# FFN loop of a two-layer block on one core: quantised rows cast to bf16 on VectorE and transposed by DMA instead of TensorE

## The chip, the core and the metric

The kernel runs on one core of a Trainium2 chip, as one program. A core has five engines that run their own instruction queues and meet through semaphores: TensorE (PE, with its weight loads shown as PEld), VectorE (DVE), ScalarE (ACT), GpSimd (POOL) and SyncE (SP), which here only issues DMAs. Data lies in device memory, in on-chip memory of 128 partitions, and in eight accumulator banks of 128 x 512 float32, named `bank` in the rows. The metric is the device time of one execution in microseconds. Before the change it is 1358.5 us, the median of three runs (1355.78, 1358.5, 1359.34).

## The reference

The input x is 8 x 256 x 512 in float32, 2048 rows of 512, processed as 16 tiles of 128 rows. Four sublayers follow each other, each on the layer norm of x and added to x with a gate: an mLSTM attention, a feed-forward network with quantised weights and activations, a cross attention, and a linear layer whose weight is assembled from bit planes. The change is in the second:

```python
def activation_quant(x):
    scale = 127.0 / jnp.clip(jnp.max(jnp.abs(x), axis=-1, keepdims=True), EPS, None)
    return jnp.clip(jnp.round(x * scale), -128, 127) / scale

def bitlinear(x, w):
    xn = rmsnorm(x)
    xq = xn + jax.lax.stop_gradient(activation_quant(xn) - xn)
    wq = w + jax.lax.stop_gradient(weight_quant(w) - w)
    return jnp.einsum('bsi,oi->bso', xq, wq)
h = jax.nn.silu(bitlinear(x, w1)) * bitlinear(x, w2)      # w1, w2: 2048 x 512
return bitlinear(h, w3)                                   # w3: 512 x 2048
```

The quantised activations are whole numbers from -127 to 127 and the quantised weights are -1, 0 or 1, so that bf16 holds both exactly.

## The kernel before

The program has four phases, one for each sublayer. The change is in `phase2`, from about 346 us to about 602 us of the profiled execution. It goes over 16 tiles of 128 rows.

For tile n the row block is normalised (statistics on VectorE, the centring and the powers on GpSimd, `norm`), its absolute maximum is taken on VectorE (`scale`), and ScalarE writes the rounded numbers plus a large constant ROUND into `y` (`y_round`). The addition of the constant does the rounding. TensorE transposes `y`, four blocks of 128 x 128, into a bank (`x_turn`), and ScalarE subtracts the constant on the way out and writes `xqT` in bf16 (`x_evac`).

The hidden row of 2048 is made in four slices k of 512. TensorE's `up` makes two products for each slice (lines 1507 and 1511, four matmuls each). ScalarE's `silu` (line 1414) reads the first one, VectorE's `product` multiplies it with the second (line 1191) and takes the slice's maximum (line 1193), and ScalarE's `square` (line 1419) sums the squares. These results use two banks and two `sil` buffers in turn.

When all four slices of tile n are there, in the next tile's turn, VectorE makes the sum and the maximum of the row (`h_sums`), GpSimd the normalisation (`h_norm`, line 1336 its last instruction), VectorE the quantising scale (`h_scale`), and ScalarE rounds the four slices in place (`h_round`, line 1425). TensorE transposes the sixteen blocks of `h` through two banks called `ring` (`h_turn`, line 1519), and ScalarE and VectorE empty them in turn into `hT` in bf16 (`h_evac`, lines 1429 and 1215). One tile later TensorE multiplies `hT` with w3 (`down`, line 1527, 16 matmuls), and VectorE adds the result to x (`residual`, line 1220).

Beside this, the phase prepares the fourth sublayer's weight: SyncE loads bit planes (`load_planes`), ScalarE takes their tanh once in each tile, and GpSimd sums them (`sum_planes`, whose first instruction is line 1342).

Each engine works strictly in the order of its own code. VectorE's order for tile n is: `h_sums` of n-1, `statistics` of n+2, `h_scale` of n-1, `dequantise` of n+1, product 0, `residual` of n-2, product 1, `h_evac`, `scale` of n+2, product 2, `h_evac`, product 3. ScalarE's is: silu 0, four `h_round` of n-1, square 0, silu 1, `x_evac`, `h_evac`, square 1, silu 2, `y_round` of n+2, `h_evac`, square 2, silu 3, square 3, `plane_tanh`. TensorE's is: up 0, `down` of n-2, up 1, `x_turn` of n+1, half of `h_turn`, up 2, the other half, up 3. Tiles 0 and 1 and tiles 14 and 15 are written out, and the others are a loop of two tiles on every engine.

The weights arrive transposed from device memory, by ten DMA transposes on SyncE's queue (lines 1130 and 1132), each of 512 x 512 in bf16, behind eleven small loads of constants and bit planes. Tile 0 needs slice k of w1 and w2 for its slice k. Slice 0 (`w_first`) was loaded in the phase before.

Of the kernel before, what the change touches and what calls it, by code (L numbers as in the profile page):

```python
# [1055 lines left out]
def phase2(core):  # L1056
# [3 lines left out]
    with ExitStack() as ph:  # L1060
# [3 lines left out]
        def w_up(g, k):  # L1064
# [12 lines left out]
        xc, y = sb("f_xc", [P, E]), sb("f_y", [P, E])  # L1077
        xqT = sb("f_xqT", [P, 2, EC, P], BF16)
        sil = sb("f_sil", [P, 2, SL])
        junk = sb("f_junk", [P, 2, SL])  # L1080
        h = sb("f_h", [P, 2, FF])
        hT = sb("f_hT", [P, FC, P], BF16)
# [10 lines left out]
        psA, psB, ring, psO, psX = core.bank[0:4:2], core.bank[1:4:2], core.bank[4:6], core.bank[6], core.bank[7]  # L1093
        names = ("chain h_chain hmax fence pool_chain pool_h_chain pool_fence mv xc r2 cq sab y x_tr x_ev a_mm b_mm sil h sq "
                 "hs rb c3 yh h_tr ev_act ev_dve o_mm res stored staged plane_in0 plane_in1 plane_th plane_sub plane_chain plane_sum plane_out fence_sp "
# [8 lines left out]
        def _(sp):  # L1104
# [7 lines left out]
            def turn_n(n):  # L1112
                sp.wait_ge(s["res"], n + 1)
                fence(sp, s["fence_sp"])
                sp.dma_start(core.x_d[bass.ds(n, 1), :, :].rearrange("a p e -> p (a e)"), x_tile(n)).then_inc(s["stored"], 16)
                sp.wait_ge(s["stored"], 16 * (n + 1))
                fence(sp, s["fence_sp"])


            for i, name in enumerate(("L1_ffn_exps", "L1_ffn_bexps", "L1_ffn_mask_weight")):  # L1120
# [12 lines left out]
            for g in range(NKV):  # L1133
                sp.dma_start(wq_place(core.pool32)[:, :, g * GD:(g + 1) * GD],
                             t["L1_xattn_Wq"].rearrange("(c p) n -> p c n", p=P)[:, :, g * GD:(g + 1) * GD]).then_inc(s["staged"], 16)
            for g in range(2):
                load_wo(core, sp, g).then_inc(s["staged"], 16)

            def turn_i(i):
                for p in range(2):  # L1140
                    sp.wait_ge(s["plane_sub"], 2 * i + p + 1)
                    fence(sp, s["fence_sp"])
                    load_planes(2 * i + 2 + p, p)
                    turn_n(2 * i + p)

            turn_i(0)
            sp.wait_ge(s["bias_made"], 1)
            sp.dma_start(core.gb_d.rearrange("(p c) -> p c", c=EC), br[:]).then_inc(s["bias_out"], 16)
            with sp.Fori(1, NT // 2 - 1) as i:
                turn_i(i)  # L1150
            turn_n(NT - 2)
            sp.wait_ge(s["plane_sum"], NT)
            sp.dma_start(core.wsum_d, wsum[:]).then_inc(s["plane_out"], 16)
            turn_n(NT - 1)
            sp.wait_ge(s["plane_out"], 16)
# [4 lines left out]
        def _(dve):  # L1160
# [52 lines left out]
            def h_evac(n, f):  # L1213
                dve.wait_ge(s["h_tr"], 4 * n + f + 1)
                dve.tensor_scalar(hT[:, 4 * f:4 * f + 4, :], ring[1][:].rearrange("p (c n) -> p c n", c=4), -ROUND, None,
                                  ALU.add).then_inc(s["ev_dve"], 1)
# [6 lines left out]
            def body(n, p, down, prev, nxt, norm):  # L1223
# [17 lines left out]
                if prev is not None:  # L1241
                    h_evac(prev, 3)
# [38 lines left out]
            dequantise(0, 0)  # L1281
            statistics(1)
# [3 lines left out]
            body(0, 0, None, None, 1, 2)  # L1286
            body(1, 1, None, 0, 2, 3)
# [1030 lines left out]
```

## Time and profile before

| What | Value |
|---|---|
| Runs, median of 3 | 1358.5 us |
| Profiled execution, its own time | 1361.28 us |
| Span of that execution in the trace | 1359.6 us |
| TensorE busy in the span | 1228.4 us (90%) |
| VectorE busy | 923.7 us (68%) |
| ScalarE busy | 772.3 us (57%) |
| GpSimd busy | 618.1 us (45%) |
| Granted TensorE clock, mean | 0.974 |

The profiled execution took 1.7 us more than its span in the trace, and 2.8 us more than the median of the runs. Busy time is the sum of an engine's instructions. TensorE's matmuls are pipelined, so its busy time overstates how hard it works. An engine that is busy most of the time need not be the one that sets the end.

### The profile page before, as it was taken

Reading aid. Unit: us, or ns where it says so; the run is one execution under the profiler, and the core shown is the slowest. Engines: PE = TensorE matmul, PEld = TensorE weight load, DVE = VectorE, ACT = ScalarE, POOL = GpSimd, SP = SyncE. Lnnn points to the kernel's source line nnn. Section 1 sums busy time; section 2 is a strip of 40 time slices with the busy share of each in tenths; the row PEclk is TensorE's granted clock in tenths of the full one; section 3 lists DMA queues with packets and bytes.
Section 4 is the critical chain, followed back from the end, with each engine's and each line's share of the span. In section 5 each row is a group of like instructions: output and inputs, shape, how many; then the busy total and the mean of one; then the engine's idle time right before and its main releaser. Section 6 shows DMA issues by size and latency. Waiting matters only on the chain. (4 is left out here: it accounts for less than half of the span.)

```text
span 1359.6 us, 23426 instructions
## 1 busy us (share of the span) xinstructions
PE 1228.4 (90%) x7370; PEld 968.2 (71%) x7370; DVE 923.7 (68%) x1850; ACT 772.3 (57%) x1800; POOL 618.1 (45%) x636
## 2 busy tenths in 40 slices
PE   3899999999589998956889999999999999999688
PEld 3788888888244454435678888888888888888466
DVE  6578888874567777637667666666665666675375
ACT  3687777764367777746555554554545545455221
POOL 4224788886456566423233343333333333333143
PEclk9899999999699999989999999999999999999989
DMA  6464354432771111120300101010010101000142
GB/s 185 153 223 166 125 168 152 155 132 78 153 258 54 62 46 54 62 91 18 109 24 26 53 1 54 23 54 23 15 51 10 54 23 54 23 16 8 44 144 107
DMA packets 79425, 110.63 MB, mean 81 GB/s; under 512 B 33793, under 2 KB 37889, under 8 KB 79105
## 3 DMA queue, kind: packets, MB, share of 16 engines
q1 hardware_dynamic: 79360, 109.82, 24.9%
q8 instruction: 35, 0.57, 0.2%
q14 instruction: 30, 0.24, 0.1%
HBM read 75.20 MB, written 28.31 MB: 76 GB/s over the span
## 5 line engine op out<-in xcount | busy, mean ns | idle before, releaser
L1905 ACT ACTIVATE pr<-bank,s_nbias,q_scale 128x256 f32<-128x256 f32 x256 | 141.2, 562 | 208.0 <-DVE s_nbias L1738 208.0
L1834 POOL TENSOR_TENSOR pr<-pr,p_rden 128x512 f32<-128x512 f32 x64 | 99.0, 1547 | 193.7 <-DVE p_rden L1742 193.7
L1830 POOL TENSOR_TENSOR q_scale<-q_me,neg_half 128x4 f32<-128x4 f32 x64 | 64.7, 1012 | 121.6 <-DVE q_me L1721 121.6
L1750 DVE TENSOR_TENSOR pT_lo<-bank,pT_hi 128x512 fp32r<-128x512 f32 x128 | 82.3, 685 | 50.9 <-ACT pT_hi L1914 49.1
L1823 POOL TENSOR_TENSOR q_sq<-q_raw 128x512 f32<-128x512 f32 x64 | 67.1, 1049 | 105.7 <-ACT q_raw L1893 105.7
L438 DVE SCALAR_TENSOR_TENSOR D<-bank,D 128x384 f32<-128x384 f32 x128 | 70.2, 553 | 65.7 <-PE bank L961 57.4
L1742 DVE RECIPROCAL p_rden<-p_den 128x4 f32<-128x4 f32 x64 | 11.4, 178 | 152.2 <-ACT pr L1905 152.2
L1966 PE MATMUL bank<-wo_hi,oT_hi 128*128 128x512 f32 x256 | 102.8, 401 | 9.3 <-DVE wo_lo L1687 7.1
L1966 PE MATMUL bank<-wq_hi,a_xT_hi 128*128 128x512 f32 x256 | 106.5, 416 | 1.7 <-DVE a_xT_lo L1706 1.7
L1966 PE MATMUL bank<-wo_hi,oT_lo 128*128 128x512 f32 x256 | 101.8, 398 | 0.0
L1966 PE MATMUL bank<-wo_lo,oT_hi 128*128 128x512 f32 x256 | 101.8, 398 | 0.0
L1966 PE MATMUL bank<-wq_hi,a_xT_lo 128*128 128x512 f32 x256 | 101.6, 397 | 0.0
L1966 PE MATMUL bank<-pool_r,a_xT_hi 128*128 128x512 f32 x256 | 101.2, 396 | 0.0
L887 PE MATMUL bank<-pool_r,cT_hi 128*128 128x512 f32 x256 | 92.7, 425 | 2.3 <-DVE l_abs L395 2.3
L633 POOL TENSOR_SCALAR_AFFINE_SELECT D<-D 128x512 f32<-128x512 f32 x64 | 43.0, 672 | 100.6 <-ACT D L758 100.2
L1893 ACT ACTIVATE q_raw<-bank 128x512 f32<-128x512 f32 x64 | 38.3, 599 | 86.7 <-PE bank L1966 86.7
L1732 DVE TENSOR_REDUCE s_nmax<-bank 128x2 f32<-128x512 f32 x128 | 82.0, 682 | 0.0
L1966 PE MATMUL bank<-k_hi,qT_hi 128*128 128x256 f32 x256 | 77.1, 301 | 1.5 <-DVE qT_lo L1725 1.5
L2011 PE MATMUL bank<-ident,pr 128*128 128x128 f32 x512 | 66.7, 273 | 8.8 <-DVE pr L1744 8.3
L626 POOL TENSOR_SCALAR w_stage_int<-w_stage 128x1024 bf16<-128x1024 f32 x24 | 71.2, 2973 | 6.0 <-DVE w_stage L494 6.0
L2011 PEld LDWEIGHTS bank<-ident,pr 128*128 128x128 f32 x512 | 58.8, 140 | 20.0 <-DVE pr L1744 10.6
L1966 PE MATMUL bank<-k_hi,qT_lo 128*128 128x256 f32 x256 | 72.3, 282 | 0.0
(291 smaller groups left out, 3805.1 us busy)
## 6 DMA issues: line engine op xcount, KB each, us to landing
w_stage<-in_L_ffn_w SPq DMA_DIRECT2D x48, 512.0 KB, 3.9
w_int_scratch<-w_stage_int SPq DMA_DIRECT2D x24, 256.0 KB, 2.3
x_res<-in_x SPq DMA_DIRECT2D x8, 512.0 KB, 6.0
ctx_in<-in_ctx SPq DMA_DIRECT2D x8, 512.0 KB, 5.4
kT_scratch<-kT_out SPq DMA_DIRECT2D x8, 512.0 KB, 3.6
v_scratch<-v_out SPq DMA_DIRECT2D x8, 512.0 KB, 4.8
planes<-in_L_ffn_pweight SPq DMA_DIRECT2D x16, 256.0 KB, 2.8
planes<-in_L_ffn_nweight SPq DMA_DIRECT2D x16, 256.0 KB, 3.0
```

The lines of the kernel that those rows point to most:

```text
L438: dve.scalar_tensor_tensor(out=d, in0=psS[i][:, 0:BLK], scalar=DH ** -0.5, in1=d, op0=ALU.mult, op1=ALU.mult).then_inc(s["C_rdy"], 1)
L626: pool.tensor_scalar(w_int[c % 2], w_buf[(NC + c) % 3], -ROUND, None, ALU.add).then_inc(s["w_int"], 1)
L633: pool.affine_select(out=d, in_=d, compare_op=ALU.is_ge, fill=0.0, base=0, pattern=[[0, 4], [1, P]], channel_multiplier=-1).then_inc(s["D_ ...
L887: mm = pe.matmul(out, *passes[k], start=(k == 0), stop=(k == len(passes) - 1))
L1732: last = dve.tensor_reduce(nmax[:, 2 * j:2 * j + 2], psS[j][:].rearrange("p (h t) -> p h t", h=2), AX.X, ALU.max, negate=True)
L1750: dve.tensor_tensor(pT_lo[:, j, :], psP[j][:], pT_hi[:, j, :].bitcast(F32), ALU.subtract).then_inc(s["p_lo"], 1)
L1823: pool.tensor_tensor(q_sq[:], q_raw[:], q_raw[:], ALU.mult).then_inc(s["q_sq"], 1)
L1830: pool.tensor_tensor(q_scale[:, p, :], q_me[:], core.neg_half[:, 0:GH], ALU.pow).then_inc(s["q_rs"], 1)
L1834: pool.tensor_tensor(pr[:, GH // 2:], pr[:, GH // 2:], rden[:, GH // 2:].unsqueeze(2).to_broadcast([P, GH // 2, S]), ALU.mult).then_inc(s[ ...
L1905: last = act.activation(pr[:, h, :], psS[h // 2][:, (h % 2) * S:(h % 2 + 1) * S], ACT.Exp, bias=nbias[:, h:h + 1], scale=q_scale[:, p, h:h ...
L1966: mm = pe.matmul(out, a_, b_, start=(start and k == 0), stop=(stop and k == n - 1))
L2011: mm = pe.transpose(psP[j][:, h * P:(h + 1) * P], pr[:, h, j * P:(j + 1) * P], core.ident[:])
```

## The change

`y` and `h` are no longer transposed on TensorE. VectorE subtracts the constant and writes bf16 (`y_cast` into `yq`, 128 x 512, and `h_cast` into `hq`, 128 x 2048), and SyncE issues one DMA transpose for each, from on-chip memory to on-chip memory (`x_turn`, `h_turn`). `x_evac`, both `h_evac` and TensorE's transposes go. `hT` has two buffers. `residual` moves on VectorE from behind product 0 to behind product 2, and `down` moves on TensorE from behind up 0 to behind up 2. SyncE no longer waits for each store of x. The loads of the third sublayer's weights are spread over tiles 2 to 7. The loops of VectorE, TensorE and SyncE are written out over all 16 tiles. ScalarE's squares write into `sil` in place of `junk`.

```diff
+            def x_turn(n):
+                sp.wait_ge(s["yq"], n + 1)
+                if n >= 2:
+                    sp.wait_ge(s["b_mm"], NSL * (n - 1))
+                sp.dma_start_transpose(xqT[:, n % 2], yq[:]).then_inc(s[f"xT{n % 2}"], 16)
+
+            x_turn(0)
             for i, name in enumerate(("L1_ffn_exps", "L1_ffn_bexps", "L1_ffn_mask_weight")):
...
             for k in range(1, NSL):
                 for g in range(2):
                     sp.dma_start_transpose(w_up(g, k), core.wq_d[g][k * SL:(k + 1) * SL, :]).then_inc(s[f"w_up{k}"], 16)
+                if k == 1:
+                    x_turn(1)
...
+            def h_turn(n, p):
+                sp.wait_ge(s["hq"], n + 1)
+                sp.dma_start_transpose(hT[:, p], hq[:]).then_inc(s[f"hT{p}"], 16)
+
+            x_turn(2)
+            for n in range(NT):
+                h_turn(n, n % 2)
+                if n + 2 < NT:
+                    sp.wait_ge(s["plane_sub"], n + 1)
+                    load_planes(n + 2, n % 2)
...
+                if n >= 1:
+                    turn_n(n - 1)
+                if 2 <= n < NKV + 4:
+                    stage_weights(n - 2)
+                if n + 3 < NT:
+                    x_turn(n + 3)
...
+            def y_cast(n):
+                dve.wait_ge(s["y"], n + 1)
+                if n >= 1:
+                    dve.wait_ge(s[f"xT{(n - 1) % 2}"], 16 * ((n - 1) // 2 + 1))
+                dve.tensor_scalar(yq[:], y[:], -ROUND, None, ALU.add).then_inc(s["yq"], 1)
+
+            def h_cast(n, p):
+                dve.wait_ge(s["yh"], NSL * (n + 1))
+                if n >= 1:
+                    dve.wait_ge(s[f"hT{1 - p}"], 16 * ((n - 1) // 2 + 1))
+                dve.tensor_scalar(hq[:], h[:, p, :], -ROUND, None, ALU.add).then_inc(s["hq"], 1)
...
                 product(n, p, 0)
-                if down is not None:
-                    residual(down, p)
                 product(n, p, 1)
                 if prev is not None:
-                    h_evac(prev, 1)
+                    h_cast(prev, 1 - p)
                 if norm is not None:
                     scale(norm)
                 product(n, p, 2)
-                if prev is not None:
-                    h_evac(prev, 3)
+                if norm is not None:
+                    y_cast(norm)
+                if down is not None:
+                    residual(down, p)
                 product(n, p, 3)
...
             scale(0)
             dequantise(0, 0)
+            y_cast(0)
             statistics(1)
```

SyncE's queue at the start of the phase, before. `b_vec` and `b_pb` are constants, `planes` the bit planes, `w1T` and `w3T` the weights:

```order
L1121 DMA b_vec<-in_L_ffn_exps 128x4
...
L1125 DMA b_pb<-in_L_ffn_nbias 128x16
...
L1109 DMA planes<-in_L_ffn_nweight 128x512
L1130 DMA_TRANSPOSE w1T<-w_int_scratch 128x4x512 x6
L1132 DMA_TRANSPOSE w3T<-w_int_scratch 128x4x512 x4
```

And with the change (`f_yq` is the cast row block, `f_xqT` its transposed form):

```order
L1123 DMA_TRANSPOSE f_xqT<-f_yq 128x4x128
L1127 DMA b_vec<-in_L_ffn_exps 128x4
...
L1131 DMA b_pb<-in_L_ffn_nbias 128x16
...
L1110 DMA planes<-in_L_ffn_nweight 128x512
L1136 DMA_TRANSPOSE w1T<-w_int_scratch 128x4x512 x2
L1123 DMA_TRANSPOSE f_xqT<-f_yq 128x4x128
L1136 DMA_TRANSPOSE w1T<-w_int_scratch 128x4x512 x4
L1140 DMA_TRANSPOSE w3T<-w_int_scratch 128x4x512 x4
```

The transpose of the first row block now stands ahead of the eleven loads and of all weights, and that of the second one ahead of the last four of w1 and w2.

VectorE's queue through one tile of the loop before, from product 0 to product 3. Line 1191 is a product, line 1220 the residual, line 1215 an `h_evac`, line 1174 the first instruction of `scale`:

```order
L1191 TENSOR_TENSOR f_h<-f_sil,bank 128x512
L1193 TENSOR_REDUCE f_hmax<-f_h 128x1
...
L1220 SCALAR_TENSOR_TENSOR x_res<-bank,f_out_s,x_res 128x512
...
L1191 TENSOR_TENSOR f_h<-f_sil,bank 128x512
L1193 TENSOR_REDUCE f_hmax<-f_h 128x1
...
L1215 TENSOR_SCALAR f_hT<-bank 128x512
...
L1174 TENSOR_REDUCE f_amax<-f_xc 128x1
...
L1191 TENSOR_TENSOR f_h<-f_sil,bank 128x512
L1193 TENSOR_REDUCE f_hmax<-f_h 128x1
...
L1215 TENSOR_SCALAR f_hT<-bank 128x512
...
L1191 TENSOR_TENSOR f_h<-f_sil,bank 128x512
```

And with the change, where `f_hq` and `f_yq` are the casts:

```order
L1210 TENSOR_TENSOR f_h<-f_sil,bank 128x512
L1212 TENSOR_REDUCE f_hmax<-f_h 128x1
L1210 TENSOR_TENSOR f_h<-f_sil,bank 128x512
L1212 TENSOR_REDUCE f_hmax<-f_h 128x1
L1244 TENSOR_SCALAR f_hq<-f_h 128x2048
L1193 TENSOR_REDUCE f_amax<-f_xc 128x1
...
L1210 TENSOR_TENSOR f_h<-f_sil,bank 128x512
L1212 TENSOR_REDUCE f_hmax<-f_h 128x1
L1237 TENSOR_SCALAR f_yq<-f_y 128x512
L1248 SCALAR_TENSOR_TENSOR x_res<-bank,f_out_s,x_res 128x512
L1210 TENSOR_TENSOR f_h<-f_sil,bank 128x512
```

The two evacuations have become a cast of 2048 elements between products 1 and 2 and one of 512 between products 2 and 3, and the residual has moved to stand between products 2 and 3 too.

## Rows read from the trace of the kernel before

**Rows 1.** Busy time by engine, tiles 2 to 13: us and (instructions); then clock, DMA share
```profile
400.00:575.00 175.00, 160.59 (x843) 84.68 (x843) 129.20 (x306) 130.79 (x261) 103.33 (x179) 1.00 0.17 57
```

**Rows 2.** Waits, 345 to 625 us: waiter <- releaser, total us, times, longest
```profile
DVE f_h L1191 <- ACT f_sil L1414: 25.9, 27, 1.7
PE bank L1519 <- ACT f_hT L1429: 11.0, 15, 1.1
```

**Rows 3.** Timeline of one steady tile: start us, us, engine, line, out<-in [idle before <-releaser]
```profile
446.49 0.69 DVE L1191 TENSOR_TENSOR f_h<-f_sil,bank 128x512 f32<-128x512 f32 x1 [0.50 <-ACT f_sil L1414]
446.81 3.62 PE L1527 MATMUL bank<-w3T,f_hT 128*128 128x512 bf16 x16
...
451.07 2.56 ACT L1425 ACTIVATE f_h<-f_h,f_c 128x512 f32<-128x512 f32 x4 [1.61 <-DVE f_c L1209]
...
451.37 0.68 DVE L1191 TENSOR_TENSOR f_h<-f_sil,bank 128x512 f32<-128x512 f32 x1
...
452.69 0.74 DVE L1220 SCALAR_TENSOR_TENSOR x_res<-bank,f_out_s,x_res 128x512 f32 x1
...
454.15 0.67 ACT L1414 ACTIVATE f_sil<-bank,f_sa 128x512 f32<-128x512 f32 x1
...
454.85 0.69 DVE L1191 TENSOR_TENSOR f_h<-f_sil,bank 128x512 f32<-128x512 f32 x1 [1.42 <-ACT f_sil L1414]
...
455.42 1.28 POOL L1342 TENSOR_TENSOR planes<-planes 128x512 f32<-128x512 f32 x1
...
456.17 0.68 DVE L1215 TENSOR_SCALAR f_hT<-bank 128x512 bf16<-128x512 f32 x1
...
456.77 0.68 DVE L1174 TENSOR_REDUCE f_amax<-f_xc 128x1 f32<-128x512 f32 x1
...
458.10 0.69 DVE L1191 TENSOR_TENSOR f_h<-f_sil,bank 128x512 f32<-128x512 f32 x1
...
460.60 0.69 DVE L1191 TENSOR_TENSOR f_h<-f_sil,bank 128x512 f32<-128x512 f32 x1 [0.50 <-ACT f_sil L1414]
```

**Rows 4.** Instructions of line 494: duration min/median/max ns, first and last start us
```profile
L494 DVE TENSOR_SCALAR w_stage<-w_stage x24: 683/690/1134, 133.3 to 306.4; 128x1024 f32<-128x1024 f32 x24
```

**Rows 5.** The same view of line 421
```profile
L421 DVE CAST mid<-resid x8: 280/280/282, 36.0 to 301.9; 16x256 bf16<-16x256 f32 x8
```

**Rows 6.** Timeline at 350 us: a GpSimd and a VectorE instruction
```profile
350.40 1.04 POOL L1317 TENSOR_TENSOR f_xc<-f_xc,f_rstd 128x512 f32<-128x512 f32 x1 [0.18 <-POOL f_xc L1315]
...
350.52 0.95 DVE L1261 TENSOR_SCALAR h_ve<-h_vr 128x32 f32<-128x32 f32 x1
```

**Rows 7.** Instructions of line 1702, in the stage that follows
```profile
L1702 DVE TENSOR_SCALAR a_xln<-a_x,a_mv,a_rstd x16: 546/1266/1267, 609.7 to 1214.2; 128x512 f32<-128x512 f32 x16
```

**Rows 8.** SyncE's queue, timeline of the start of the stage
```profile
346.72 0.34 SPq L1121 DMA_DIRECT2D b_vec<-in_L_ffn_exps  x1
...
351.85 15.72 SPq L1130 DMA_TRANSPOSE w1T<-w_int_scratch  x6
```

**Rows 9.** Instructions of line 1130, and issue to landing in us
```profile
L1130 SPq DMA_TRANSPOSE w1T<-w_int_scratch x6: 1943/2424/3951, 351.9 to 365.2; - x6
...
DMA to landing us min/median/max: 4.6/5.2/6.5
```

**Rows 10.** Timeline of tile 0: first quantised row block, arrival of the last weights
```profile
353.75 0.72 ACT L1402 ACTIVATE f_y<-f_xc,f_cq 128x512 f32<-128x512 f32 x1 [1.75 <-DVE f_cq L1179]
...
370.26 1.89 PE L1507 MATMUL bank<-w1T,f_xqT 128*128 128x512 bf16 x4 [1.52 <-DMA w1T<-w_int_scratch]
...
371.94 1.88 PE L1511 MATMUL bank<-w1T,f_xqT 128*128 128x512 bf16 x4
...
373.93 0.69 DVE L1191 TENSOR_TENSOR f_h<-f_sil,bank 128x512 f32<-128x512 f32 x1 [0.80 <-PE bank L1511]
```

**Rows 11.** Timeline of the end of the stage, tile 15
```profile
590.03 2.56 ACT L1425 ACTIVATE f_h<-f_h,f_c 128x512 f32<-128x512 f32 x4 [2.25 <-DVE f_c L1209]
...
596.03 5.03 PE L1527 MATMUL bank<-w3T,f_hT 128*128 128x512 bf16 x16 [0.88 <-DVE f_hT L1215]
```

More of the change, by code:

```diff
@@ L1136, in _ @@
[L1136 to L1148, printed above, removed]
@@ L1149, in _, with stage_weights @@
-            with sp.Fori(1, NT // 2 - 1) as i:
-                turn_i(i)
-            turn_n(NT - 2)
+            def stage_weights(k):
+                if k < NKV:
+                    cols = slice(k * GD, (k + 1) * GD)
+                    sp.dma_start(wq_place(core.pool32)[:, :, cols], t["L1_xattn_Wq"].rearrange("(c p) n -> p c n", p=P)[:, :, cols]
+                                 ).then_inc(s["staged"], 16)
+                else:
+                    load_wo(core, sp, k - NKV).then_inc(s["staged"], 16)
@@ L1285, in _ @@
             last_add()
-            body(0, 0, None, None, 1, 2)
-            body(1, 1, None, 0, 2, 3)
-            with dve.Fori(1, NT // 2 - 1) as i:
-                body(2 * i, 0, 2 * i - 2, 2 * i - 1, 2 * i + 1, 2 * i + 2)
-                body(2 * i + 1, 1, 2 * i - 1, 2 * i, 2 * i + 2, 2 * i + 3)
-            body(NT - 2, 0, NT - 4, NT - 3, NT - 1, None)
-            body(NT - 1, 1, NT - 3, NT - 2, None, None)
+            y_cast(1)
+            for n in range(NT):
+                body(n, n % 2, n - 2 if n >= 2 else None, n - 1 if n >= 1 else None, n + 1 if n + 1 < NT else None,
+                     n + 2 if n + 2 < NT else None)
             h_sums(NT - 1, 1)
             h_scale(NT - 1, 1)
+            h_cast(NT - 1, 1)
             residual(NT - 2, 0)
-            for f in (1, 3):
-                h_evac(NT - 1, f)
             residual(NT - 1, 1)
@@ L1400, in y_round @@
                 act.wait_ge(s["cq"], n + 1)
[L1401 removed]
+                act.wait_ge(s["yq"], n)
                 act.activation(y[:], xc[:], ACT.Copy, scale=cq[:], bias=ROUND).then_inc(s["y"], 1)
[L1404 to L1407 removed]
             def silu(n, p, k):
@@ L1442, in body @@
                 silu(n, p, 1)
-                if nxt is not None:
-                    x_evac(nxt, 1 - p)
-                if prev is not None:
-                    h_evac(prev, 0)
                 square(n, p, 1)
@@ L1450, in body @@
                     y_round(norm)
-                if prev is not None:
-                    h_evac(prev, 2)
                 square(n, p, 2)
@@ L1486, in _ @@
                 h_round(NT - 1, 1, q)
-            for f in (0, 2):
-                h_evac(NT - 1, f)
         @block.tensor
         def _(pe):
-            def x_turn(n):
-                pe.wait_ge(s["y"], n + 1)
-                pe.wait_ge(s["x_ev"], n)
-                for c in range(EC):
-                    mm = pe.transpose(psX[:, c * P:(c + 1) * P], y[:, c * P:(c + 1) * P], core.ident[:])
-                mm.then_inc(s["x_tr"], 1)
             def up(n, p, k):
                 if k == 0:
-                    pe.wait_ge(s["x_ev"], n + 1)
+                    pe.wait_ge(s[f"xT{p}"], 16 * (n // 2 + 1))
                 if isinstance(n, int) and n == 0 and k > 0:
@@ L1512, in up, with body @@
                 mm.then_inc(s["b_mm"], 1)
[L1514 to L1520 removed]
             def down(n):
                 pe.wait_ge(s["res"], n)
[L1524 to L1525 removed]
+                pe.wait_ge(s[f"hT{n % 2}"], 16 * (n // 2 + 1))
                 for c in range(FC):
[L1527 removed]
+                    mm = pe.matmul(psO[:], hT[:, n % 2, c, :], w3T[:, c, :], start=(c == 0), stop=(c == FC - 1))
                 mm.then_inc(s["o_mm"], 1)
[L1530 removed]
+            def body(n, p, down_n):
                 up(n, p, 0)
+                up(n, p, 1)
+                up(n, p, 2)
                 if down_n is not None:
                     down(down_n)
[L1534 to L1552 removed]
+                up(n, p, 3)
+            for n in range(NT):
+                if n == 2:
+                    pe.wait_ge(s["w_down"], 16 * NSL)
+                body(n, n % 2, n - 2 if n >= 2 else None)
             down(NT - 2)
[L1554 removed]
             down(NT - 1)
```

66 lines of the change are left out of this document (11 added, 55 removed).

## The prediction

> **What bounds the kernel now.** I read the page's table of busy time first, then the stretches of this phase, the waits, and last the timeline of one tile. TensorE is busy 160.6 us of the 175 us in which tiles 2 to 13 run, at full clock, and the other three engines 103 to 131 us [rows 1]. That looks like a loop bound by TensorE, which is what the change would relieve. The waits say otherwise. Of VectorE's waits ahead of its products, 25.9 us are for ScalarE's silu, and TensorE's own waits ahead of its transposes (11.0 us) are for ScalarE to empty a bank [rows 2]. TensorE waits for the others, not they for it.
>
> The timeline of one tile shows the loop as four steps from product to product on VectorE [rows 3]: product 3 at 446.49, product 0 at 451.37, product 1 at 454.85, product 2 at 458.10, product 3 of the next tile at 460.60. The tile takes 14.11 us, and each step has its own limit.
> - 3 to 0, 4.88 us: last square, row sums on VectorE, `h_norm` on GpSimd, scale on VectorE.
> - 0 to 1, 3.48 us: ScalarE rounds four slices (451.07, 2.56 us), squares, makes silu 1 at 454.15. The residual at 452.69 lies in VectorE's idle time.
> - 1 to 2, 3.25 us: VectorE alone. Product and maximum end at 456.17, `h_evac` takes its place until 456.77, `scale` until 458.10, with no wait.
> - 2 to 3, 2.50 us: ScalarE again (y_round, `h_evac`, square, silu).
>
> TensorE stands in none of the four.
>
> **Steps 3 to 0 and 0 to 1: no change.** Both go through instructions that stay as they are. Taking 20 transposes off TensorE shortens nothing there. `down` moves behind up 2. It can start about 1.6 us after product 0 (0.7 for the product that frees the bank, then four matmuls), takes 3.6 us [rows 3] and is done near 5.2 us, up 3 near 6.9. In the new order the residual needs `down` at 9.4 us and product 3 needs up 3 at 10.0 (sums below), so TensorE has 3 to 4 us to spare.
>
> **Step 1 to 2: +0.97 us.** The evacuation goes and the cast of 2048 elements comes. 1024 float32 elements from on-chip memory to on-chip memory take 0.69 us [rows 4], 256 elements written as bf16 take 0.28 us [rows 5]. That is 0.53 ns an element and 0.14 us besides, so 2048 take 1.24 us. Start to start is 0.08 us less than the duration (456.17 to 456.77 for 0.68 us, rows 3), so 1.16 in place of 0.60: +0.56.
>
> Then GpSimd. A VectorE instruction of 32 elements that began at 350.52 took 0.95 us and ended with GpSimd's at 351.44 [rows 6]. A 512-element one takes 0.55 us at the least and 1.27 in the median, in a stage where GpSimd is working [rows 7]. Against that, line 494 with 1024 elements has its median at its minimum [rows 4]. The cast would start at 456.17, while GpSimd's instruction of 455.42 runs to 456.70 [rows 3]. If it waits, its 1.09 us of elements end at about 457.82 and not at 457.41: +0.41. I take the wait, since GpSimd's instruction of 455.42 is a TENSOR_TENSOR of 512 elements, as the one in rows 6. The ends are 0, and +1.5 if GpSimd's next instruction also goes first.
>
> The Trainium skill ("SBUF — State Buffer", section "SBUF: two separate sides") says that VectorE and GpSimd share a port pair as an exclusive lock which the first to start holds for its whole instruction. By that rule line 494 should wait as often as line 1702, which its median does not show. By the rule the wait costs the 0.41, by line 494's median it costs nothing.
>
> **Step 2 to 3: -0.18 us.** VectorE now has product and maximum (1.32 us, 454.85 to 456.17), the cast of 512 elements (0.28 + 256 x 0.53 ns = 0.42, start to start 0.34) and the residual (0.74, start to start 0.66): 2.32 us in place of 2.50. ScalarE, rid of one evacuation, no longer sets it. The residual had cost nothing where it was.
>
> A tile becomes 14.11 + 0.97 - 0.18 = 14.90 us, +0.79. Twelve tiles (2 to 13) give +9.5. Tile 1 has a cast but no residual, about +0.5. Tiles 14 and 15 have no `scale`, and there ScalarE and VectorE balance, about 0. Loop: **+10.0 us**.
>
> **The DMA transposes.** No row shows one that reads on-chip memory. The nearest are those of the weights: 512 x 512, the same 512 KB as `hq`, occupy the queue 2.42 us and land 5.2 us after issue [rows 9]. `hq` is cast by 6.4 us after product 0 of tile n+1, and `down` needs it 1.6 us after product 0 of tile n+2, 10.1 us later, so 5.2 us is covered. The change adds two waits to VectorE: `h_cast` for the landing of the last `hT`, with `scale` and product 2 queued behind it, and `y_cast` for that of the last `xqT`, with the residual and product 3 behind it. The first transfer is issued a whole tile before (13 us), the second behind the former tile's residual, so some 13 us before as well: both have 8 us to spare. SyncE then has about 2.6 + 0.8 us of transposes and 1.2 us of other issues in 14.9. I take 2.6 and 5.2 for `hq` and 0.8 of queue for `yq`, with the bounds 0.3 (a plain issue, rows 8) and 2.6 of queue, and 2.5 to 10 us for `hq` to land, since nothing here excludes half or twice the row's value.
>
> **Start of the phase: +9.9 us.** SyncE's queue begins at 346.72, and its first weight transpose is issued at 351.85, after 5.13 us of loads [rows 8]. Now the first entry is the transpose of the row block, which waits for the cast. `y` is ready at 353.75 + 0.72 = 354.47 [rows 10], the cast ends at 354.9, and the whole queue stands until then. Then 0.1 + 0.8 + 5.13, so the first weight transpose is issued at 360.9, 9.1 us later than before. The row block of tile 1 adds 0.8 ahead of the last weights. These decide the end of tile 0: TensorE waits for them until 370.26 and product 3 follows at 373.93 [rows 10]. All else in tile 0 has that time as cover. With the bounds of the queue time 8.9 to 13.5.
>
> **End of the phase: +4.9 us.** Rounding ends at 590.03 + 2.56 = 592.59, `down` starts at 596.03 and takes 5.03 us, to 601.06 [rows 11]. With the change: cast to 593.85, landing at 599.1. TensorE has then been idle since `down` of tile 14, and 4 matmuls at the lower clock level, 1.2 GHz, start 1.68 us apart from the next 4 (370.26 to 371.94, rows 10), so sixteen take 6.9 us: 606.0. Bounds +2 to +10.
>
> **Sum.** 10.0 + 9.9 + 4.9 = 24.8 us on the profiled execution's 1361.3 (span 1359.6 and 1.7 around it), so 1386.1. That execution is 2.8 us over the median of the runs, so against the median it is 1358.5 + 24.8 = **1383 us**, 1.8% slower.
>
> **Rivals.**
> 1. *TensorE is the bound after all* (faster). For it: 160.6 of 175 us busy. Its 48 products take 48 x 0.22 = 10.6 us of the 14.11 (0.22 from the sixteen in 3.62 us, rows 3), so up to 3.5 us a tile of transposes and waits for empty banks would go. Twelve tiles give -42, and with start and end +15 the time is 1331. It decides from the point where a product on VectorE waits for a bank and not for `f_sil`. Against it: no product in rows 3 does.
> 2. *Transposes from on-chip memory are several times slower.* They are hidden until SyncE's work for a tile passes 14.9 us, which is at 10.9 us for `hq`, 4.2 times the row's 2.6. At eight times it is 21 + 5.2 + 1.2 = 27.4 us a tile, +13.3 x 14 = +186, and with start and end some +35: 1580. For it: no row shows the form. Against it: size and type are those of rows 9.
> The Trainium skill ("VectorE: DVE Perf Modes", section "The three transpose paths") gives 1.309 us for a DMA transpose of 128 x 128 against 0.390 on TensorE. As an estimate from that page, twenty of them one by one are 26 us a tile, close to this rival. Rows 9 have sixteen such blocks in 2.42 us of queue, so the rows do not show them one by one.
> 3. *TensorE's clock falls in the loop.* It now works 48 x 0.22 = 10.6 us of 14.9, with its longest slack between up 1 and up 2. In tile 0 it ran at 1.2 GHz after such waits [rows 10]. A stretch of it is covered by the 3 to 4 us above. A whole loop of it is 48 x 0.42 = 20.2 us a tile, +6.1 x 14 = +85, so 1458.
> 4. *The late start is absorbed.* If tile 0 didn't wait for the weights, and the cast not for GpSimd, the loop would give +5 and the end +5: 1368. Against it: TensorE waits for exactly these weights [rows 10].
>
> **Chances.** The forecast, with or without the GpSimd wait, 0.70. Rival 2 0.09, rival 3 0.08, rival 1 0.05, rival 4 0.05, and 0.03 that gains and losses cancel. The low end is the loop without the wait (+4), start +8.9 and end +2, less a few: 1371. The high end is the wait at twice its price, start +13.5 and end +10, and something of rival 3: 1403. A measurement of this kernel tells about 0.3% from no change. Faster 0.05, same 0.03, slower 0.92.
>
> **What would show it.** In the profile with the change: product to product 4.9, 3.5, 4.2 and 2.3 us; the cast of `hq` at 1.2 us alone or 1.6 beside GpSimd; TensorE waiting for the last weights until about 380, and product 3 of tile 0 near 384; rounding of tile 15 near 610 and its `down` 6.5 us behind the rounding's end, with 16 matmuls in 6.9 us. It is wrong if TensorE's waits in the loop are for `hT` (rival 2), if the granted clock between tiles 2 and 13 is below 1 and products wait for TensorE (rival 3), or if step 3 to 0 is shorter than 4.7 us (rival 1).

## The result, and the profile with the change

| | Before | With the change |
|---|---|---|
| Runs, median (lowest to highest), 4 each | 1357.8 us (1355.8 to 1359.3) | 1378.4 us (1377.7 to 1379.0) |
| Ratio of the two, 95% interval | | 1.0152 (1.0135 to 1.0170) |
| Profiled execution, its own time | 1361.3 us | 1379.0 us |
| Span in the trace | 1359.6 us | 1376.4 us |
| TensorE busy | 1228.4 us | 1201.9 us |
| VectorE, ScalarE, GpSimd busy | 923.7, 772.3, 618.1 us | 928.2, 750.8, 628.9 us |

The change makes the kernel 1.5% slower: +20.6 us between the medians, where +24.8 was forecast (from 1358.5 us, the median of the first three runs of before). TensorE has 26 us less to do, and the kernel has got nothing for it.

First the stretch of [rows 1], in the profile with the change. The columns are the stretch, its length, busy time and instructions of TensorE, of its weight loads, of VectorE, ScalarE and GpSimd, then the granted clock, the DMA engines' share, and GB/s:

```profile
400.00:575.00 175.00, 135.09 (x560) 53.40 (x572) 131.30 (x298) 109.05 (x215) 113.19 (x176) 0.96 0.56 133
```

TensorE went from 160.6 to 135.1 us and ScalarE from 130.8 to 109.1. VectorE, whose row decides step 1 to 2, went up by 2.1. The DMA engines' share rose from 0.17 to 0.56, in part because the next sublayer's weights are now loaded in this stretch. Next the waits from 345 to 625 us, as in [rows 2] (who waited for what: total us, times, longest):

```profile
DVE f_h L1210 <- ACT f_sil L1434: 31.7, 16, 2.3
...
PE bank L1510 <- DVE f_h L1210: 29.2, 24, 3.4
...
PE bank L1506 <- ACT f_sil L1434: 20.9, 23, 1.7
...
PE bank L1517 <- DMA f_hT<-f_hq: 8.9, 2, 5.0
```

TensorE's freed time became waiting for VectorE and ScalarE. The two waits for the transposed h are both at the end of the phase. In the loop there is none.

The timeline of one steady tile with the change, as [rows 3] (start us, us, engine, line, output and input, idle time before it and what ended it):

```profile
455.10 0.68 DVE L1210 TENSOR_TENSOR f_h<-f_sil,bank 128x512 f32<-128x512 f32 x1
...
459.96 0.68 DVE L1210 TENSOR_TENSOR f_h<-f_sil,bank 128x512 f32<-128x512 f32 x1
...
463.43 0.69 DVE L1210 TENSOR_TENSOR f_h<-f_sil,bank 128x512 f32<-128x512 f32 x1 [2.08 <-ACT f_sil L1434]
...
464.01 1.28 POOL L1367 TENSOR_TENSOR planes<-planes 128x512 f32<-128x512 f32 x1
...
464.76 1.61 DVE L1244 TENSOR_SCALAR f_hq<-f_h 128x2048 bf16<-128x2048 f32 x1
...
465.36 1.90 POOL L1370 TENSOR_TENSOR planes<-planes,plane_w 128x512 f32<-128x512 f32 x1
...
467.57 0.68 DVE L1210 TENSOR_TENSOR f_h<-f_sil,bank 128x512 f32<-128x512 f32 x1
...
468.89 0.41 DVE L1237 TENSOR_SCALAR f_yq<-f_y 128x512 bf16<-128x512 f32 x1
...
469.22 0.74 DVE L1248 SCALAR_TENSOR_TENSOR x_res<-bank,f_out_s,x_res 128x512 f32<-128x512 f32 x1
...
469.88 0.68 DVE L1210 TENSOR_TENSOR f_h<-f_sil,bank 128x512 f32<-128x512 f32 x1
```

Line 1210 is the product. From product 3 (455.10) to product 3 (469.88) a tile takes 14.78 us. Its steps are 4.86, 3.47, 4.14 and 2.31 us, where they were 4.88, 3.48, 3.25 and 2.50. The casts are lines 1244 and 1237. Ahead of the h cast stands an idle time of 2.08 us that the cast does not use, because product 1 is queued ahead of it.

The start of the phase, beside [rows 8] and [rows 10]. SPq is SyncE's queue:

```profile
348.65 0.72 ACT L1427 ACTIVATE f_y<-f_xc,f_cq 128x512 f32<-128x512 f32 x1 [1.75 <-DVE f_cq L1198]
...
349.86 1.21 SPq L1123 DMA_TRANSPOSE f_xqT<-f_yq  x1
...
356.48 5.42 SPq L1136 DMA_TRANSPOSE w1T<-w_int_scratch  x2
...
361.95 1.48 SPq L1123 DMA_TRANSPOSE f_xqT<-f_yq  x1
...
363.47 9.42 SPq L1136 DMA_TRANSPOSE w1T<-w_int_scratch  x4
...
375.75 1.89 PE L1506 MATMUL bank<-w1T,f_xqT 128*128 128x512 bf16 x4 [1.04 <-DMA w1T<-w_int_scratch]
...
379.45 0.69 DVE L1210 TENSOR_TENSOR f_h<-f_sil,bank 128x512 f32<-128x512 f32 x1 [2.89 <-PE bank L1510]
```

The first weight transpose is issued 7.83 us after the first row block's rounding began, where it had been 1.90 us ahead of it. Product 3 of tile 0 comes 30.80 us after that rounding, where it came 20.18 after.

And the end of the phase, beside [rows 11]:

```profile
604.28 2.56 ACT L1445 ACTIVATE f_h<-f_h,f_c 128x512 f32<-128x512 f32 x4 [2.25 <-DVE f_c L1228]
...
606.87 1.23 DVE L1244 TENSOR_SCALAR f_hq<-f_h 128x2048 bf16<-128x2048 f32 x1 [2.44 <-ACT f_h L1445]
...
608.13 1.71 SPq L1153 DMA_TRANSPOSE f_hT<-f_hq  x1
...
612.52 5.29 PE L1517 MATMUL bank<-w3T,f_hT 128*128 128x512 bf16 x16 [5.01 <-DMA f_hT<-f_hq]
...
617.86 0.75 DVE L1248 SCALAR_TENSOR_TENSOR x_res<-bank,f_out_s,x_res 128x512 f32<-128x512 f32 x1 [9.10 <-PE bank L1517]
```

Cast, transfer and a slow last product stand one behind the other. From product 3 of tile 15 (599.63) to the last residual it is 18.23 us, where it was 15.72 (585.38 to 601.10).

| Stretch | Before, us | After, us | Difference | Forecast |
|---|---|---|---|---|
| Start: first y rounding to product 3 of tile 0 | 20.18 | 30.80 | +10.6 | +9.9 |
| Loop: from there to product 3 of tile 15 | 211.45 | 220.18 | +8.7 | +10.0 |
| End: from there to the last residual | 15.72 | 18.23 | +2.5 | +4.9 |

The forecast of 1383 us is 4.6 us above the median, and its range of 1371 to 1403 holds it. The three stretches make +21.8 us. The profiled executions differ by less, 17.7 us (their spans by 16.8), since the phase ahead is 5.1 us shorter in the second (353.75 to 348.65 us until the first rounding), though none of its code has changed. One of the experiments looks at that. What follows the phase is 758.5 us in both.

### The profile page after: what moved, and what is told of

Same layout as the page of the kernel before. It is cut to its first block and busy times, and to the rows that moved or that the text cites. A ratio compares the mean times of both kernels' runs of the same rounds, so it can differ in the third digit from the quotient of the medians.

```text
span 1376.4 us, 22250 instructions
## 1 busy us (share of the span) xinstructions
PE 1201.9 (87%) x7034; PEld 928.7 (67%) x7050; DVE 928.2 (67%) x1850; ACT 750.8 (55%) x1752; POOL 628.9 (46%) x636
## 5 line engine op out<-in xcount | busy, mean ns | idle before, releaser
L1506 PE MATMUL bank<-w1T,f_xqT 128*128 128x512 bf16 x187 | 52.3, 401 | 33.7 <-ACT f_sil L1434 20.9
L1510 PE MATMUL bank<-w1T,f_xqT 128*128 128x512 bf16 x189 | 56.5, 426 | 24.2 <-DVE f_h L1210 24.1
```

Source lines behind the costliest of these rows:

```text
L1510: mm = pe.matmul(psB[k % 2][:], xqT[:, p, c, :], w_up(1, k)[:, c, :], start=(c == 0), stop=(c == EC - 1))
```

## The experiments

Each ran beside the kernel before on the same chip. That kernel's median was 1357.8 us beside the change, and 1355.8 to 1356.6 beside the experiments, so a difference of some 2 us between medians of different groups says nothing; the ratio to before is the safer number. Five tests of the causes come first, each made alone on the kernel with the change (1378.4 us, 1.0152 of before).

**Is TensorE the bound? Twenty idle transposes a tile.** A function `turns` issues transposes of the identity into banks 4, 5 and 7, and nothing waits for them:

```diff
                 up(n, p, 1)
+                turns((2, 0, 1))
                 up(n, p, 2)
+                turns((0, 1))
```

> TensorE gets back as many fp32 128 by 128 transposes as the change took from it, 20 in a tile, of the identity into banks that nobody reads; nothing waits for them. Theory (TensorE is not the bound of the loop, so taking the transposes from it was worth nothing): tile 14.78 to 15.0, total 1377 to 1382. Rival 1 of the prediction (TensorE is the bound, its freed time is the gain): each tile grows by their 2.2 us and the total by about 31 us, to 1409.

Measured: 1377.7 us, 1.0156 of before (1.0139 to 1.0173), with a tile of 14.76 us. Two views of its profile, the page's first row and the stretch as above:

```profile
PE 1232.3 (90%) x7370; PEld 967.4 (70%) x7370; DVE 928.5 (67%) x1850; ACT 750.5 (55%) x1752; POOL 627.8 (46%) x636
...
400.00:575.00 175.00, 154.60 (x804) 78.55 (x805) 131.14 (x297) 109.39 (x215) 112.98 (x177) 1.00 0.57 133
```

TensorE is busy 30 us longer than without them, and the time is the same. Whoever sees 90% on the page and takes TensorE for the bound has here the answer: 30 us of its work cost nothing. The test was made on the changed kernel. That TensorE wasn't the bound before either is shown by the change itself, which took 26 us from it and left the steps 3 to 0 and 0 to 1 where they were. Rival 1 of the prediction falls. The granted clock of the stretch is 1.00 here and 0.96 with the change, so that dip costs a tile at most 0.02 us.

**The start: SyncE's order.** The first row block's transpose goes behind the eleven loads, the second behind the last weights of w1 and w2:

```diff
-            x_turn(0)
             for i, name in enumerate(("L1_ffn_exps", ...
...
             for p in range(2):
                 load_planes(p, p)
+            x_turn(0)
             for k in range(1, NSL):
...
-                if k == 1:
+                if k == NSL - 1:
                     x_turn(1)
```

> Only SyncE's order at the start of the FFN phase is changed: the first row block's DMA transpose stands behind the eleven small loads instead of ahead of them, and the second row block's behind the last pair of first-weight transposes. Theory (the start term is SyncE's queue): the eleven loads run before the first row block is rounded, the first w1T pair starts about 2.4 us after that rounding's start instead of 7.8, and the third pair, with no row-block transpose ahead of it, 7 us earlier; from the first rounding to product(0,3) 30.8 us becomes about 24, and the time falls by 5.5 to 7 us, to about 1372. Rival (the late start is absorbed later in the loop, or TensorE's cold clock sets the start): the stretch or the total stays within 1 us of the changed kernel's 1378.

Measured: 1371.4 us, 1.0117 (1.0100 to 1.0134). Its timeline of SyncE's queue and product 3 of tile 0:

```profile
350.09 0.72 ACT L1427 ACTIVATE f_y<-f_xc,f_cq 128x512 f32<-128x512 f32 x1 [1.75 <-DVE f_cq L1198]
...
351.29 1.21 SPq L1123 DMA_TRANSPOSE f_xqT<-f_yq  x1
352.54 13.35 SPq L1136 DMA_TRANSPOSE w1T<-w_int_scratch  x6
...
371.94 0.69 DVE L1210 TENSOR_TENSOR f_h<-f_sil,bank 128x512 f32<-128x512 f32 x1 [0.86 <-PE bank L1510]
```

The first weight transpose now comes 2.45 us after the rounding's start, as worked out. The stretch to product 3 takes 21.85 us, some 2 us less than the expected 24, and 8.95 less than with the change. The loop (219.99 us) and the end (18.2) are as they were. Between the medians it is 7.0 us. The profile with the change has the longest start of the five that were taken with that order of SyncE's queue: 30.80 us, and 28.99, 29.61, 28.49 and 30.45 in the tests of the cast, the residual, GpSimd and the idle transposes, none of which touches the start's order. Their mean is 29.67. With the new order it is 21.85 here and 21.35 to 21.75 in the four kernels below, so the order is worth about 8 us. The late start is the queue's order and is not absorbed: rival 4 falls as well.

**The loop: the cast in VectorE's idle time.**

```diff
                 product(n, p, 0)
-                product(n, p, 1)
                 if prev is not None:
                     h_cast(prev, 1 - p)
+                product(n, p, 1)
```

> One line of VectorE's order is moved: the cast of h to bf16 stands between product 0 and product 1 of the tile, where VectorE is idle for 2.1 us, instead of behind product 1. Theory (the loop's end is set by VectorE's row of instructions, the cast's 1.6 us in it): step 1 to 2 falls from 4.14 to about 2.7, step 0 to 1 grows from 3.47 to about 3.9 because the cast waits for the end of the rounding, the tile falls from 14.78 to about 13.8, and the time by 12 to 15 us to about 1365, so that of the 0.67 us that a tile gained over the kernel before nothing is left. Rival (TensorE is the bound): no change in the tile, 1378.

Measured: 1361.2 us, 1.0031 (1.0019 to 1.0044). One line moved takes back 17 us, more than the expected 12 to 15. One tile of it:

```profile
452.55 0.68 DVE L1210 TENSOR_TENSOR f_h<-f_sil,bank 128x512 f32<-128x512 f32 x1
...
454.07 1.04 POOL L1342 TENSOR_TENSOR f_xc<-f_xc,f_rstd 128x512 f32<-128x512 f32 x1 [0.18 <-POOL f_xc L1340]
...
454.83 1.36 DVE L1244 TENSOR_SCALAR f_hq<-f_h 128x2048 bf16<-128x2048 f32 x1 [0.89 <-ACT f_h L1445]
...
455.10 1.31 POOL L1343 TENSOR_SCALAR f_ms<-f_mv,f_rstd 128x1 f32<-128x1 f32 x1
...
456.12 0.68 DVE L1210 TENSOR_TENSOR f_h<-f_sil,bank 128x512 f32<-128x512 f32 x1
...
458.71 0.68 DVE L1210 TENSOR_TENSOR f_h<-f_sil,bank 128x512 f32<-128x512 f32 x1
...
461.02 0.68 DVE L1210 TENSOR_TENSOR f_h<-f_sil,bank 128x512 f32<-128x512 f32 x1
```

Steps 3.57, 2.60, 2.31 and 4.86: a tile of 13.34 us. The cast is still made, but it costs 0.10 us (step 0 to 1, 3.47 to 3.57) and no longer 1.5. That is 0.76 us a tile *less* than in the kernel before, whose evacuation stood in step 1 to 2 as well. The waste in the loop was the place, not the cast. My expectation put step 0 to 1 at 3.9, but the cast takes 1.36 us in this place and not 1.6. The loop shortens by 18.3 us in the trace (201.91 for 220.18).

**Does GpSimd stretch the cast?** Its four instructions on the bit planes are cut to a few columns, as in the first of them, so this kernel leaves out the sums of the bit planes:

```diff
-                pool.tensor_tensor(d, d, planes[:, p, 1, :], ALU.subtract)...
+                pool.tensor_tensor(d[:, 0:4], d[:, 0:4], planes[:, p, 1, 0:4], ALU.subtract)...
```

> The changed kernel with GpSimd's four bit-plane instructions of each tile shrunk from 128 to 512 columns to 1 to 4 columns; it leaves out the sums of the bit planes. Nothing else moves. Theory (the h cast takes 1.61 us in the loop and not the 1.22 us of the end of the phase because GpSimd's plane instructions stand beside it): the cast falls to 1.22, step 1 to 2 from 4.14 to 3.75, 0.4 us a tile, 5 to 6 us of the total, 1372.5. Rival (the cast's length in the loop comes from something else, ScalarE's or TensorE's reads beside it): the cast stays at 1.6 and the total at 1378.

Measured: 1374.3 us, 1.0131 (1.0113 to 1.0149). The group of the cast with the change, and in this kernel (duration ns min/median/max, first and last start us):

```profile
L1244 DVE TENSOR_SCALAR f_hq<-f_h x16: 1217/1604/1617, 389.1 to 606.9; 128x2048 bf16<-128x2048 f32 x16
```
```profile
L1244 DVE TENSOR_SCALAR f_hq<-f_h x16: 1215/1217/1227, 387.1 to 599.3; 128x2048 bf16<-128x2048 f32 x16
```

All sixteen casts take 1.22 us, step 1 to 2 is 3.75 us, and a tile is 14.39. The wait for GpSimd is there and is worth 0.39 us a tile. The loop is 5.5 us shorter (214.66), within the 5 to 6 that I expected, and the medians differ by 4.1.

**The residual's place.** Residual and `down` go back to where they were before the change:

```diff
                 product(n, p, 0)
+                if down is not None:
+                    residual(down, p)
                 product(n, p, 1)
...
                     y_cast(norm)
-                if down is not None:
-                    residual(down, p)
                 product(n, p, 3)
```

> The residual add goes back behind product 0 on VectorE and the down product behind the tile's first up product on TensorE, as in the kernel before; both casts stay where they are. Theory: step 2 to 3 is ScalarE's chain (sum of squares, then the sigmoid) with or without the residual, which ends 0.1 us ahead of it; the step falls from 2.31 to 2.05 at the most, 0 to 4 us of the total, 1374 to 1378. Rival (the moved residual is a large part of the loss in the loop): step 2 to 3 falls by the residual's whole 0.67 us, 9 us of the total, 1369.

Measured: 1377.5 us, 1.0164 (1.0147 to 1.0181). Between the medians that can't be told from nothing. The trace shows the size: step 2 to 3 is 2.05 and 2.14 us by turns, the loop 218.34 us, 1.8 less than with the change. The residual's new place costs about 0.2 us a tile, the rest of its 0.67 was hidden.

**All three moves together.**

> The three moves together: SyncE's order of the start (measured alone: 7 us less than the changed kernel), the early cast (alone: 17 us less), residual and down product back in their old places (alone: 1 us less). Theory (the three act on different stretches: the start, step 1 to 2, step 2 to 3): they add up, 1378.4 - 7 - 17 - 1 to 3 = 1351 to 1354, some 4 us below the kernel before. Rival (the early cast is bound by the down product on TensorE, which the third move now puts ahead of the up product that product 1 of the next steps waits for): more than 1358, no better than the early cast with the start's order less its 7 us.

Measured: 1348.0 us, 0.9939 (0.9922 to 0.9956): faster than the kernel before. Start 21.35 us, loop 198.12, end 18.73. Against the change the three stretches are 31.0 us shorter, where the moves alone had given 8.95, 18.3 and 1.8 in their own stretches, 29.1 in sum. For the phase as a whole the traces add up: from the first rounding to the last residual it is 9.2, 19.6 and 2.7 us shorter with the single moves, 31.4 in sum. The medians agree less well. The single moves gave 7.0, 17.2 and 0.9 us, 25.1 in sum, from which I expected 1351 to 1354, and the three together give 30.4. A ratio is known to about 2 us only, and where the rest of these 5 us comes from stays open.

**The end in halves.** The last cast and its transpose in two pieces, the last product behind them, and 16 idle transposes on TensorE in between:

```diff
+                    for g in range(2):
+                        sp.wait_ge(s["hq"], n + 1 + g)
+                        sp.dma_start_transpose(hT[:, 1, 8 * g:8 * g + 8], hq[:, 1024 * g:1024 * g + 1024]).then_inc(s[f"hT{1 - g}"], 16)
...
+            for g in range(2):
+                dve.wait_ge(s["yh"], NSL * (NT - 1) + 2 * g + 2)
+                dve.tensor_scalar(hq[:, 1024 * g:1024 * g + 1024], h[:, 1, 1024 * g:1024 * g + 1024], -ROUND, None, ALU.add)...
...
+            for c in range(16):
+                pe.transpose(core.bank[4][:, (c % 4) * P:(c % 4 + 1) * P], core.ident[:], core.ident[:])
```

> The three moves, and at the end of the phase the last tile's cast and its DMA transpose in two halves of 1024 columns, each as its roundings are done, the last down product in two halves behind them, and 16 small transposes of the identity on TensorE in the idle time ahead of it. Theory (the end is a chain of rounding 2.56, cast 1.23, landing 4.3, cold down product 5.3): the first half lands about 2 us earlier, the second half 0.5, the down product ends 1 to 3 us earlier, the more if TensorE is at full clock then; the total 1 to 4 us below that of the three moves alone. Rival (the two transposes go one behind the other and the second lands later than the whole did, the clock falls again anyway): 0 to +1 us.

Measured: 1344.2 us, 0.9916 (0.9896 to 0.9936), 3.9 us below the three moves alone. The two intervals overlap a little, and the trace shows where the gain is: the end takes 15.38 us, where it took 18.73:

```profile
571.99 2.56 ACT L1453 ACTIVATE f_h<-f_h,f_c 128x512 f32<-128x512 f32 x4 [2.26 <-DVE f_c L1233]
...
574.15 2.61 SPq L1162 DMA_TRANSPOSE f_hT<-f_hq  x2
...
577.54 5.14 PE L1547 MATMUL bank<-w3T,f_hT 128*128 128x512 bf16 x16 [4.47 <-DMA f_hT<-f_hq]
```

The last product starts 5.55 us after the rounding's start, where it started 8.24 after with the change. It still took 5.14 us, where it took 5.79 with the three moves alone. Of the 3.35 us that the end is shorter, 2.7 are the earlier start of the product, which comes from the halves. Whether the rest is owed to the idle transposes isn't shown.

**Keep TensorE busy up to the last product.** The same kernel again, and beside it one with 52 instead of 16 idle transposes. The edit is `range(16)` to `range(52)`.

> The three moves and the halves at the end a second time, beside the next kernel on the same chip: 1344 again, within 2 us.

> As the kernel with the halves at the end, but with 52 instead of 16 small transposes of the identity between the last two down products, so that TensorE is busy until the first half lands. Theory (the last down product takes 5.1 us instead of 3.6 because the granted clock stands at its lower level after 4.5 us of idleness): the product takes 3.6 to 4 us, the end comes 1 to 1.5 us earlier. Rival (the clock is lowered there anyway, or the transposes run past the landing): the product still takes 5.1 us or starts later, total the same or up to 1 us longer.

Measured: 1344.1 us, 0.9912 (0.9898 to 0.9926), for the first, and 1345.3 us, 0.9918 (0.9905 to 0.9932), for the second: no difference. The last product in either, with the granted clock (second to last but one column of the stretches) around it. First with 16 transposes, second run, then with 52:

```profile
573.43 1.91 PE L1542 MATMUL bank<-ident 128*128 128x128 f32 x16
...
578.07 3.61 PE L1547 MATMUL bank<-w3T,f_hT 128*128 128x512 bf16 x16 [2.73 <-DMA f_hT<-f_hq]
...
578.00:581.70 3.70, 3.61 (x16) 1.50 (x16) 0.00 (x0) 0.00 (x0) 0.00 (x0) 1.00 1.04 385
```
```profile
573.59 5.84 PE L1542 MATMUL bank<-ident 128*128 128x128 f32 x52
...
579.48 3.40 PE L1547 MATMUL bank<-w3T,f_hT 128*128 128x512 bf16 x15
```

With 52 the product ran at the upper level (granted clock 1.00 from 579.0 to 582.9), but the transposes ended at 579.43, 1.2 us later than the product could start by its sister's measure (3.37 us after the transfers' start at 574.87), and ate the gain. And the 16 transposes gave two answers: the same kernel had its last product in 5.14 us in one execution, at a granted clock of 0.50 (1.2 GHz) from 577.5 to 580, and in 3.61 us in another, at 1.00 (2.4 GHz). In the first TensorE had been idle 4.5 us ahead of it, in the second 2.7. The theory that its idleness decides agrees with these three last products, but not with the product of tile 14 just ahead of them. Behind 2.55 us of idle time it took 3.61 us in the first execution (from 567.71, clock 1.00), and behind 2.56 us it took 5.30 in the second (from 568.29, clock 0.50 from 570.0 to 571.2). The slow product of tile 14 is also why the same 16 transposes ended later in the second execution, and the idle time behind them was shorter. The length of the idle time just ahead doesn't decide alone, and what else does stays open.

**Why was the phase ahead shorter?** The kernel before, unchanged, once more.

> The kernel before, unchanged, profiled a second time. In its first profile the FFN phase began (the first row block's rounding) at 353.75, in the seven profiles of changed kernels between 347.90 and 350.09, though no code ahead of it differs. Theory (one execution's clock dips fall at another place): the second profile begins near 350, with the steps of the loop as they were (3.47, 3.25, 2.51, 4.87). Rival (the change really shortens the phase ahead, by where its buffers or loads lie): near 353.7 again.

Measured: one run of 1355.3 us. Its first rounding, and then the stretch that differs, in this profile and in the first one of before:

```profile
347.66 0.72 ACT L1402 ACTIVATE f_y<-f_xc,f_cq 128x512 f32<-128x512 f32 x1 [1.75 <-DVE f_cq L1179]
...
34.00:68.00 34.00, 30.84 (x243) 26.31 (x244) 21.00 (x44) 26.02 (x63) 8.75 (x10) 1.00 0.44 154
```
```profile
34.00:68.00 34.00, 29.20 (x208) 24.18 (x208) 19.55 (x41) 22.50 (x55) 7.98 (x9) 0.90 0.44 153
```

347.66 and not 353.75: the change has no part in it. TensorE did 243 matmuls in this stretch at a granted clock of 1.00, and 208 at 0.90 in the first profile. That the clock is the whole reason isn't shown. In this profile start, loop and end take 20.02, 211.24 and 15.96 us, so the three differences become 10.8, 8.9 and 2.3 us, 22.0 in sum. The medians show 20.6. With the mean of the five starts, 29.67 us, in place of the longest the sum is 20.9.

## Why the prediction was right, and where it missed

**What bounds the loop: right.** Behind product 3 of tile 0 and up to the last product of tile 14 no product on VectorE waits for a bank, and 320 idle transposes on TensorE cost nothing.

**Steps 3 to 0 and 0 to 1: right.** 4.86 and 3.47 us for 4.88 and 3.48.

**Step 1 to 2: +0.89 us, forecast +0.97.** The cast alone was put at 1.24 us from [rows 4, 5] and takes 1.22. Beside GpSimd it takes 1.61, as forecast. The mechanism can be read off the tile above. GpSimd's instruction of 464.01 ends at 465.29, and the cast that began at 464.76 ends at 466.37, which is 1.08 us after that. GpSimd's next, issued at 465.36, shows 1.90 us and not its usual 1.04: it ends 0.89 us after the cast. Each waits for the other to end and then does its own work. With the early cast it is the same: GpSimd ends at 455.11, the cast 1.08 us later, and GpSimd's 128 x 1 instruction of 455.10 shows 1.31 us where it takes 0.34 alone. By the Trainium skill ("SBUF — State Buffer", section "SBUF: two separate sides") GpSimd and a VectorE instruction in a 2-port perf mode share a port pair as an exclusive lock, which the first to start holds for its whole instruction. If the cast is such an instruction, these three pairs agree.

The prediction read from the median of line 494 [rows 4] that it doesn't wait. The median hides what the single instructions show. In 8 of its 24 instances it began while GpSimd's line 633 was under way, took 0.77 to 1.13 us in place of 0.69 and ended 0.54 or 0.55 us after GpSimd in each (0.87 us from 153.08, with line 633 from 152.77 to 153.41). In eight it had GpSimd idle beside it or began as GpSimd's instruction ended. In the other eight it began while GpSimd's line 626 was under way and still took 0.68 us (from 170.73, with line 626 from 169.75 to 172.53). Why it is spared beside line 626 stays open.

The 0.08 us by which the step is shorter than its sum: line 1193, the first of `scale`, follows 1.53 us after the cast's start, not 1.57 (466.29 after 464.76), and product 2 follows 1.28 us after line 1193, where it had been 1.33 [rows 3].

**Step 2 to 3: right**, 2.31 us for 2.32. The cast of 512 elements takes 0.41 us, forecast 0.42.

**Loop: 8.7 us, forecast 10.0.** A tile takes 14.78 us and not 14.90, +0.67 and not +0.79. Most of that is step 1 to 2 (0.08), the other three are 0.02, 0.01 and 0.01 shorter than forecast. Twelve tiles of 0.12 are 1.4 us. Tiles 1, 14 and 15 together gave +0.6, forecast +0.5.

**The DMA transposes of on-chip data: the mechanism right, the size off.** The two groups (queue time ns min/median/max, first and last start), and under each its landing:

```profile
L1153 SPq DMA_TRANSPOSE f_hT<-f_hq x16: 1318/1859/2881, 390.7 to 608.1; - x16
...
DMA to landing us min/median/max: 4.2/4.3/4.8
```
```profile
L1123 SPq DMA_TRANSPOSE f_xqT<-f_yq x16: 1195/1308/1481, 349.9 to 573.9; - x16
...
DMA to landing us min/median/max: 2.4/3.9/8.6
```

For h the weights' rows [rows 9] had given 2.6 us of queue and 5.2 to land. It is 1.9 and 4.3. For the row block the queue time is 1.3 us and not a quarter of the weights'. The cost has a part that doesn't shrink with the size. Both are hidden in the loop. The figure of the Trainium skill ("VectorE: DVE Perf Modes", section "The three transpose paths") of 1.309 us for one 128 x 128 block would make sixteen of them, one by one, 21 us, as an estimate from that page. They land in 4.3, so no run here shows the blocks one by one. Rival 2 falls.

**Start: +10.6 us, forecast +9.9.** The queue stands until the cast is done, then come the transpose, the loads, the weights, as in the sum. The two row-block transposes take 1.21 and 1.48 us of the queue, where 0.8 each had been taken, 1.1 us more in all. Against that, the six weight transposes behind them take 14.84 us of the queue (5.42 and 9.42), where they took 15.72 [rows 8], and the prediction had left them unchanged. So two small misses nearly cancel here, which is luck. And the 10.6 is one execution's number: the five profiles with this start give 8.3 to 10.6 us over the 20.18 of before, 9.5 in the mean. Part of that spread is TensorE's clock. The last eight matmuls of tile 0 took 3.6 us with the change (1.89 us from 375.75 and 1.91 from 377.43) and 1.9 us in the kernel without plane sums (1.04 us from 375.41 and 1.03 from 376.28).

**End: +2.5 us, forecast +4.9.** Here the prediction missed most. Two of its terms were too large: the landing (4.3 us, not 5.2) and the last product (5.3 us, not 6.9). I had the sixteen matmuls all at the lower level. They were for the first part only:

```profile
612.50:615.00 2.50, 2.48 (x6) 0.87 (x7) 0.00 (x0) 0.00 (x0) 0.00 (x0) 0.51 0.97 401
615.00:618.00 3.00, 2.82 (x11) 1.02 (x9) 0.14 (x1) 0.00 (x0) 0.00 (x0) 0.84 0.00 0
```

The granted clock is 0.51 in the first 2.5 us and 0.84 in the rest. The row for it stood ahead of the prediction: the last `down` of before, also behind a wait, took 5.03 us [rows 11]. I took the price of a steadily cold stretch from [rows 10] instead.

**Clock in the loop.** The stretch of tiles 2 to 13 has 0.96, where it had 1.00 before, and no product waits for TensorE there. It stays inside the slack that the prediction had named, and rival 3 falls.

**The time stamps.** Product 3 of tile 0 was forecast near 384, it came at 379.45. The rounding of tile 15 near 610, it came at 604.28. Both are early mostly by the 5.1 us of the phase ahead.

## What to carry to other kernels

A busy share does not tell who is waited for. Read one steady tile from one recurring instruction to its next, name the limit of each step, and ask in which step a new instruction lands: the same cast cost 1.5 us behind a product and 0.1 in the idle time ahead of it. Moving it turned +1.5% into +0.3%, and with the start's order, the residual's old place and the end in halves it became -0.6 to -0.9%. When work moves from an engine to a queue, the queue's order at the start of the phase is part of the change. An entry that waits for data holds up every load behind it that waits for nothing, here about 8 us for two small transposes. And where a loop hides a transfer, its last pass doesn't: look at the end, and split it there.

## What the runs showed that I had not expected

- On-chip DMA transposes are paid in DMA engine time: from 530 to 575 us, where neither kernel loads the next sublayer's weights, the engines' share rose from 0.19 to 0.42 and their traffic from 64 to 102 GB/s, for 640 KB a tile to transpose. Nothing in this stretch of the loop waits for them.
- A GpSimd instruction of 128 x 1 elements can stand 1.31 us instead of 0.34 when a VectorE cast is under way, so the wait costs both sides.
- Two executions of one kernel gave its last product 5.14 and 3.61 us, by the clock alone. An end that hangs on a lone product behind a wait varied by 1.5 us here.
